# Deeper rings in a graph network on one core, and row normalisation moved to GpSimd in the first dense stage

## What was changed

- The moments stage gets 8 query buffers (before 2), 4 buffers for the edge attributes (before 3), and a ring of 16 units for the rows (before 8). The next query is loaded after `parted` (the comparison) and no longer after `counted`. ScalarE compares three units ahead. All gathers of source rows are issued here, and VectorE takes the statistics of 24 of the 33 units of them here, which before came after the first dense stage.
- In the first dense stage GpSimd normalises the tiles that VectorE normalised, and issues a gather of destination rows after each unit.
- In the first edge stage VectorE normalises the destination rows (three tiles a unit, ReLU left to the later copy), ScalarE the source rows alone, four units ahead (before two).
- The other dense stages get rings of 12 units, in which `pre_n`, `n` and `h_new` are one buffer. All dense stages turn into two PSUM buffers, two units ahead, with four buffers for the turned rows.

```diff
+DEEP_RING = 12
...
+        def source_stats(dve, u):
+
+            dve.wait_ge(src_got[u % RING], 16 * J * (u // RING + 1))
+            for t in range(u * J, u * J + J):
+                last = nc.vector.bn_stats(edge_stats[:, t:t + 1], src_h[:, t:t + 1])
+            last.then_inc(e_seen, 1)
...
-        BESIDE_MOMENTS = 7 * E_TILES // 10
-        ASK_RING, E_RING = 2, 3
+        BESIDE_MOMENTS = E_TILES + EDGE_UNITS - RING
+        ASK_RING, E_RING, X_RING = 8, 4, 16
+        STATS_EVERY, STATS_LAG, STATS_BESIDE = 4, 20, 24
...
                 for u in range(0, DENSE_UNITS, 2):
                     sp.wait_ge(x_seen, min(u + 2, DENSE_UNITS))
-                    load(u + RING)
+                    load(u + X_RING)
                     if u % ASK_EVERY == 2 and u >= 6:
                         v = u // ASK_EVERY - 1
-                        sp.wait_ge(counted, v + 1)
+                        sp.wait_ge(parted, v + 1)
                         load_query(v + ASK_RING)
...
+                for v in range(3):
+                    take_sides(v)
                 for v in range(EDGE_UNITS):
-                    act.wait_ge(q_loaded[v % ASK_RING], 32 * (v // ASK_RING + 1))
-                    nc.scalar.activation(side[v % ASK_RING][0:RANK_TILES, :], query[v % ASK_RING][:], ACTF.Sign, bias=tile_bias[:]).then_inc(sided, 1)
-                    if v:
-                        edges_out(v - 1)
-                edges_out(EDGE_UNITS - 1)
+                    edges_out(v)
+                    take_sides(v + 3)
...
+            deep = not edge and not norm
+            R = DEEP_RING if deep else RING
...
+                pre_n, h_new = (n, n) if deep else (ring("pre_n"), ring("h_new"))
+                turns = 1 if edge else 2
+                h_ts = 2 * turns
...
-                NORM_AHEAD = 2 if edge else 4
+                NORM_AHEAD = 4
...
+                    def norm_pool(u):
+
+                        i, k = u // R, u % R
+                        pool.wait_ge(in_loaded[k // 2], IN * (i + 1))
+                        wait(pool, diff_done, u - R + 1)
+                        mean, rstd = unit_of(moment[:, MEAN], u), unit_of(moment[:, RSTD], u)
+                        for j in range(pool_tiles(k)):
+                            last = nc.gpsimd.tensor_scalar(h[:, k, j:j + 1, :], h_in[:, k, j:j + 1, :], mean[:, j:j + 1], rstd[:, j:j + 1],
+                                                           ALU.subtract, ALU.mult)
+                        last.then_inc(normed_rows, 1)
+
+                    tasks = list(pool_work(pool)) if pool_work is not None else []
+                    if norm:
+                        for u in range(units):
+                            norm_pool(u)
+                            if u >= NORM_AHEAD and tasks:
+                                tasks.pop(0)()
...
                     def norm_edges(i, k):
...
-                        for first, source, dest in ((0, v_in, v), (E_TILES, h_in, h)):
-                            shift, rstd = (unit_of(edge_moment[:, m, first:first + E_TILES], u) for m in (SHIFT, RSTD))
-                            for j in range(J):
-                                last = nc.scalar.activation(dest[:, k, j:j + 1, :], source[:, k, j:j + 1, :], ACTF.Relu,
-                                                            bias=shift[:, j:j + 1], scale=rstd[:, j:j + 1])
+                        shift, rstd = (unit_of(edge_moment[:, m, 0:E_TILES], u) for m in (SHIFT, RSTD))
+                        for j in range(J):
+                            last = nc.scalar.activation(v[:, k, j:j + 1, :], v_in[:, k, j:j + 1, :], ACTF.Relu,
+                                                        bias=shift[:, j:j + 1], scale=rstd[:, j:j + 1])
...
+                    def norm_dve_edges(i, k):
...
+                        for j in range(J):
+                            last = nc.vector.tensor_scalar(h[:, k, j:j + 1, :], h_in[:, k, j:j + 1, :], rstd[:, j:j + 1], shift[:, j:j + 1],
+                                                           ALU.mult, ALU.add)
+                        last.then_inc(normed_rows, 1)
```

More of the change, by code:

```diff
@@ L61, in wait, with each_unit @@
     eng.wait_ge(sem, value)
-def each_unit(eng, units, body):
-    whole = units // RING
-    for k in range(min(RING, units)):
+def each_unit(eng, units, body, ring=RING):
+    whole = units // ring
+    for k in range(min(ring, units)):
         body(0, k)
@@ L70, in each_unit, with ahead, width, exists @@
         with eng.Fori(1, whole - 1) as i:
-            for k in range(RING):
+            for k in range(ring):
                 body(i, k)
[L73 to L89, removed]
+    for u in range(max(ring, ring * (whole - 1)), units):
+        body(u // ring, u % ring)
+def ahead(i, k, d, ring=RING):
+    return i + (k + d) // ring, (k + d) % ring
+def width(i, k, units, ring=RING):
+    return 1 if isinstance(i, int) and ring * i + k == units - 1 else 2
+def exists(i, k, units, ring=RING):
+    return not isinstance(i, int) or 0 <= ring * i + k < units
 def build(nc, x, src_col, dst_col, dst_next_col, dst_tile, dst_tile_before, dst_back, dst_back_after, src_tab, rank_tab,
@@ L101, in dense_rows, with rows @@
     def dense_rows(table, first=0):
-        def rows(i, k, w):
-            u = RING * i + k
+        def rows(u, w):
             start = LAST_DENSE_ROW if isinstance(u, int) and first + u == DENSE_UNITS - 1 else (first + u) * U
@@ L163, in build @@
         dst_h = sb("dst_h", [P, E_TILES, C])
-        got_x_src, got_x_dst = sem("got_x_src"), sem("got_x_dst")
+        src_got = [sem(f"src_got{k}") for k in range(RING)]
+        got_x_dst = sem("got_x_dst")
         got_h = [sem(f"got_h{i}") for i in range(ROUNDS - 1)]
@@ L307, in pool_round1 @@
         def pool_round1(pool):
-            yield from gather(src_h, x, src_idx, got_x_src)
+            for t, task in enumerate(gather(src_h, x, src_idx, None, [src_got[t // J % RING] for t in range(E_TILES)])):
+                u = t // J
+                if t % J == 0 and u >= RING:
+                    yield lambda u=u: pool.wait_ge(src_got[u % RING], 16 * J * (u // RING))
+                yield task
             yield from gather(dst_h, x, dst_safe, got_x_dst)
-            yield lambda: pool.wait_ge(got_x_src, ALL_TILES)
             yield lambda: pool.wait_ge(got_x_dst, ALL_TILES)
-        BESIDE_MOMENTS = 7 * E_TILES // 10
-        ASK_RING, E_RING = 2, 3
+        BESIDE_MOMENTS = E_TILES + EDGE_UNITS - RING
+        ASK_RING, E_RING, X_RING = 8, 4, 16
+        STATS_EVERY, STATS_LAG, STATS_BESIDE = 4, 20, 24
         E_SLOTS = [len(range(k, EDGE_UNITS, E_RING)) for k in range(E_RING)]
@@ L319, in build @@
         with phase() as st:
-            x_rows = sb("x_rows", [P, RING, U * C // P], stack=st)
+            x_rows = sb("x_rows", [P, X_RING, U * C // P], stack=st)
             x_stats = sb("x_stats", [P, DENSE_UNITS * J, 6], stack=st)
-            x_loaded = [sem(f"x_loaded{k}", st) for k in range(0, RING, 2)]
+            x_loaded = [sem(f"x_loaded{k}", st) for k in range(0, X_RING, 2)]
             x_seen, x_step, x_rooted, x_scaled = (sem(n, st) for n in ("x_seen", "x_step", "x_rooted", "x_scaled"))
@@ L365, in _ @@
                     load_query(v)
+                for u in range(RING, X_RING, 2):
+                    load(u)
                 for u in range(0, DENSE_UNITS, 2):
                     sp.wait_ge(x_seen, min(u + 2, DENSE_UNITS))
-                    load(u + RING)
+                    load(u + X_RING)
                     if u % ASK_EVERY == 2 and u >= 6:
                         v = u // ASK_EVERY - 1
-                        sp.wait_ge(counted, v + 1)
+                        sp.wait_ge(parted, v + 1)
                         load_query(v + ASK_RING)
@@ L387, in project @@
                     pe.wait_ge(e_loaded[v % E_RING], 16 * (v // E_RING + 1))
-                    wait(pe, e_copied, v - 1)
+                    wait(pe, e_copied, v)
                     for j in range(J):
@@ L468, in _ @@
                         back_tasks[u]()
+                    if u % STATS_EVERY == 0 and 0 <= u - STATS_LAG < STATS_EVERY * STATS_BESIDE:
+                        source_stats(dve, (u - STATS_LAG) // STATS_EVERY)
                 dve.wait_ge(x_seen, DENSE_UNITS)
@@ L568, in gru_phase @@
                 x_in = ring("x_in") if x_source is not None else None
-                rz, pre_n, n, diff, h_new = ring("rz", 2 * C), ring("pre_n"), ring("n"), ring("diff"), ring("h_new")
-                h_t = [sb(f"{name}_h_t{k}", [C + 1, U], stack=st) for k in range(2)]
+                rz, n, diff = ring("rz", 2 * C), ring("n"), ring("diff")
+                pre_n, h_new = (n, n) if deep else (ring("pre_n"), ring("h_new"))
+                turns = 1 if edge else 2
+                h_ts = 2 * turns
+                h_t = [sb(f"{name}_h_t{k}", [C + 1, U], stack=st) for k in range(h_ts)]
                 if edge:
@@ L573, in gru_phase @@
                     v = ring("v_normed") if edge_norm else v_in
```

(103 more changed lines are left out.)

141 lines of the change are left out of this document (74 added, 67 removed).

## The computation

```python
h = jnp.maximum(_layernorm(x), 0.0)
# layer 0: three rounds of
m = h @ weight[i]
agg = segment_sum(m[src], dst)
h = gru_cell(agg, h, w_ih, w_hh, b_ih, b_hh)   # r, z = sigmoid; n = tanh(i_n + r * h_n)
                                               # h = (1 - z) * n + z * h
x = x + h
# layer 1: attention over the edges on relu(layernorm(x)), 8 heads
score = exp(clip(sum(K[src] * Q[dst] / sqrt(12) * E), -5, 5))
x = x + segment_sum(V[src] * score, dst) / (segment_sum(score, dst) + 1e-6)
```

## Baseline

| | us |
|---|---|
| time, median of 3 runs | 2144.82 (2140.8 to 2147.19) |
| time of the profiled execution | 2138.47 |
| its span in the trace | 2136.7 |
| TensorE busy | 1530.4 (72%) |
| VectorE busy | 1404.0 (66%) |
| ScalarE busy | 979.6 (46%) |
| GpSimd busy | 774.5 (36%) |

### One profiled run, no edit

One profiled execution on the slowest core, in us unless ns is written; L12 is line 12 of the kernel. 1 busy time (PEld: TensorE's weight loads), 2 busy tenths in 40 slices (PEclk: granted clock), 3 DMA queues, 4 the chain that ended last, 5 costly groups with the idle time before them and its releaser, 6 DMA issues. The chain is left out here.

```text
span 2136.7 us, 28079 instructions
## 1 busy us (share of the span) xinstructions
PE 1530.4 (72%) x6458; PEld 1113.8 (52%) x6458; DVE 1404.0 (66%) x3211; ACT 979.6 (46%) x2047; POOL 774.5 (36%) x704
## 2 busy tenths in 40 slices
PE   2454448999933666659899969788399788358885
PEld 1222225666622444436666658666278566247774
DVE  3222247999994333337889957699668699856664
ACT  0111117888833333435666623266333356245552
POOL 4700007773000000007750000188500388577775
PEclk9855558999967777779999989899789899655565
DMA  4644425665412111115654445478546488523220
GB/s 123 156 127 122 122 81 150 176 173 157 142 47 83 67 63 60 59 43 150 176 167 148 147 132 170 135 209 235 141 159 213 153 230 235 159 56 83 64 72 24
DMA packets 218956, 278.20 MB, mean 130 GB/s; under 512 B 27687, under 2 KB 183049, under 8 KB 218879
## 3 DMA queue, kind: packets, MB, share of 16 engines
q1 hardware_dynamic: 188255, 234.49, 35.5%
q0 software_dynamic: 22176, 33.12, 7.1%
q10 hardware_dynamic: 8448, 9.74, 1.5%
HBM read 171.52 MB, written 87.25 MB: 121 GB/s over the span
## 5 line engine op out<-in xcount | busy, mean ns | idle before, releaser
L179 POOL DMA_INDIRECT src_h<-h_table,src_row x198 | 237.5, 1199 | 791.3 <-POOLq L141 731.6
L708 PE MATMUL all_gates<-w_h,all_h_t 97*128 97x288 f32 x1572 | 427.3, 408 | 0.0
L708 PEld LDWEIGHTS all_gates<-w_h,all_h_t 97*128 97x128 f32 x1572 | 279.3, 191 | 56.6
L708 PE MATMUL edge_gates<-w_h,edge_h_t 97*128 97x288 f32 x594 | 225.0, 465 | 0.0
L712 PE MATMUL edge_gates<-w_f,edge_agg_t 97*128 97x288 f32 x594 | 220.3, 457 | 0.0
L768 ACT ACTIVATE all_rz<-all_gates 128x576 f32<-128x576 f32 x262 | 170.4, 650 | 104.1 <-PE all_gates L708 99.3
L768 ACT ACTIVATE edge_rz<-edge_gates 128x576 f32<-128x576 f32 x99 | 64.4, 650 | 301.6 <-PE edge_gates L712 299.0
L179 POOL DMA_INDIRECT src_h<-in_x,src_idx x99 | 98.2, 992 | 263.5 <-POOLq L141 209.3
L179 POOL DMA_INDIRECT dst_h<-x_edge,dst_row_idx x99 | 122.6, 1238 | 183.6 <-POOLq L141 153.7
L812 DVE TENSOR_TENSOR_SCAN edge_agg_t<-edge_goes_on,edge_agg_t,edge_agg_ps 96x384 f32<-96x384 f32 x99 | 99.4, 1004 | 111.7 <-PE edge_agg_ps L692 111.1
L379 PE MATMUL apart<-side,tile_step 102*126 102x384 f32 x66 | 54.1, 924 | 145.8 <-ACT side L535 145.8
(11 more groups left out here) (212 smaller groups left out, 3409.9 us busy)
## 6 DMA issues: line engine op xcount, KB each, us to landing
h_table<-all_h_new SPq DMA_DIRECT2D x130, 288.0 KB, 2.3
x_rows<-in_x SPq DMA_DIRECT2D x65, 288.0 KB
all_h_in<-in_x SPq DMA_DIRECT2D x65, 288.0 KB
all_h_in<-h_table SPq DMA_DIRECT2D x65, 288.0 KB
edge_v_in<-src_h SPq DMA_DIRECT2D x48, 288.0 KB
edge_goes_on<-goes_on SPq DMA_DIRECT2D x48, 288.0 KB
all3b_h_in<-h_table SPq DMA_DIRECT2D x33, 288.0 KB
all3b_x_in<-in_x SPq DMA_DIRECT2D x33, 288.0 KB
```

The source lines that it names most:

```text
L179: yield lambda t=t: nc.gpsimd.indirect_dma_start(dest[:, t] if len(dest.shape) == 3 else dest[:, t:t + 1], None, table, bass.IndirectOffse ...
L708: last = nc.tensor.matmul(gates[par][:, j, 0:G3], h_t[par][:, P * j:P * (j + 1)], w_h[:], start=True, stop=True)
```

## Timing with the edit

The kernel now needs 11.1% less time.

The kernel takes 1904.62 us (median of 4 runs, 1899.67 to 1906.96) against 2142.81 us before on the same chip: a ratio of 0.8887 with a 95% interval of 0.8858 to 0.8916. The span of the profiled execution is 1904.1 us.

A forecast was written before the change was run, and what follows sets the result against it. The prediction took the kernel as a chain of stages with barriers between them and added the stages' savings: 95 + 15 + 150 + 5 + 20 = 285 us less. It stated 1862 us, range 1795 to 1935.

The forecast's parts named there:

- Moments stage: In the moments stage, more buffers and earlier loads take ScalarE's query wait off the path: 5 to 5.5 us a step, 95 us less.
- Sums over gathered source rows: At the start of the first edge stage: these sums move into the moments stage, worth some 15 us.
- First edge stage: A normalisation lead of four, split over two engines, ends TensorE's wait for normalised rows: about 4.2 us a unit, near 150 us less.
- First dense stage: Normalisations leave full VectorE, but ScalarE and TensorE follow closely and GpSimd needs about 2 us a unit: only 5 us less.
- strongest way to a slower end: In the first dense stage, GpSimd normalises near 2 us a tile for 196 tiles, giving about 2200 us; slower had chance 0.02.
- Deep rings: In the four other dense parts, as the prediction counted them, deep rings take some 20 us of load waits away.

## Looking back

### Why the prediction was right, and where its sum was off

The main cause of the gain is that two stages no longer pay a round trip in each unit: the moments stage a load of a query (147 us less with the set-up), the first edge stage a normalisation (154 us less). Undoing the first alone (two query buffers) cost 108 us of stage time and brought the kernel to 2014.91 us; undoing the second alone (a lead of two units) cost 134 us and brought it to 2038.4 us. The prediction's terms add up to 285 us less, which gives 1859.8 us and not quite the 1862 us that it states. The 1862 us missed the measured 1904.62 us by 43 us, inside the range of 1795 to 1935, and that is luck in part: errors of both signs cancelled. Had the moments stage gained only the 95 us that the prediction gave it, the kernel would have come to about 1957 us, outside the range.

- **Moments stage: right in mechanism, mis-sized.** The prediction took the wait for the query off the path and let TensorE's own work (about 4.5 us a step) or the transfers set a pace of 5 to 5.5 us for each of the 33 query steps, 95 us less. The comparisons of the queries, the first line before the change and the second after it (duration in ns as least, median and most; first and last start in us), now take 125.8 / 33 = 3.8 us a step instead of 8.2:

```profile
L379 PE MATMUL apart<-side,tile_step x66: 847/873/1008, 37.1 to 308.1; 102*126 102x384 f32 x66
L397 PE MATMUL apart<-side,tile_step x66: 486/845/1008, 35.5 to 161.3; 102*126 102x384 f32 x66
```

Both limits were sized too slow. The transfers reached 313 GB/s with a DMA share of 1.05, where no window of before passed 237 GB/s. TensorE was busy 106.46 of the 120 us from 40 to 160, 3.4 us a step: the granted clock rose from 0.5 to 0.66, so more of its work ran at 2.4 GHz.
- **Sums over gathered source rows: right.** The prediction gave 15 us for moving them from the start of the first edge stage into the moments stage. The time from the last turn of the first dense stage to the first turn of the edge stage, where they stood, fell from 59.0 to 47.8 us, 11.2 less.
- **First edge stage: right.** Predicted 150 us less by a lead of four, measured 153.7. TensorE runs there at a granted clock of 1.00 instead of 0.74, as its pauses between units are gone; with the lead of two put back, the clock was 0.74 again.
- **First dense stage: the step that failed.** The prediction gave GpSimd about 2 us a unit for a gather of 1.1 us and 1.5 normalisations, which leaves 0.6 us for a normalisation, a price that no row of before has, and expected 5 us less. From first to last turn the stage went from 274.9 to 342.5 us, 67.6 more. A normalisation on GpSimd took 965 ns on the mean (692 at the median, up to 1902) where VectorE takes 323 ns. With the gather of 1165 ns and its gap that makes 2.78 us of work a unit against about 2.1 us of the old pace; even at the 692 ns it would be 2.4 us. The prediction named GpSimd's normalising as the strongest way to a slower end, but only at near 2 us a tile; half of that was enough to hold the stage. Its price for that end, about 2200 us, does not come out of its own figures either: 196 tiles of 2 us and 99 gathers of 1.1 us make some 500 us, 225 more than the old stage and so a kernel near 2100 us.
- **A second limit that I did not see.** The same stage also turns two units ahead now, which takes a unit from the lead of the normalisation. The four combinations, first to last turn in us, and under them the lines that they are read from (before the change, the change, one turn ahead alone, VectorE alone, both):

```
                          turn two ahead    turn one ahead
GpSimd normalises              342.5             345.1
VectorE normalises             334.2             275.5
```

```profile
L688 PE MATMUL all_turn<-ident,all_x_normed x393: 270/273/447, 326.4 to 601.3; 128*96 128x128 f32 x197
L736 PE MATMUL all_turn<-ident,all_x_normed x393: 270/273/422, 179.1 to 521.6; 128*96 128x128 f32 x197
L736 PE MATMUL all_turn<-ident,all_x_normed x393: 270/273/422, 180.0 to 525.1; 128*96 128x128 f32 x197
L731 PE MATMUL all_turn<-ident,all_x_normed x393: 270/273/449, 180.4 to 514.6; 128*96 128x128 f32 x197
L731 PE MATMUL all_turn<-ident,all_x_normed x393: 270/273/450, 180.6 to 456.1; 128*96 128x128 f32 x197
```

Either alone holds the stage at 334 us or more; only taking both away gives 275.5 us and a kernel of 1846.19 us, 58 us faster than the change. A single undo showed next to nothing: with VectorE normalising again the kernel took 1897.25 us, with one turn buffer again 1913.99 us.

- **Deep rings: right in one of three places.** The prediction counted 20 us from "four other dense parts"; there are three. The second dense stage gained 29.0, of which 19.1 stay with one turn buffer and so come from the rings. Both parts of the third lost 17.2 and 21.2 us, with one turn buffer just as with two, so that the rings and their shared buffer are what is left of the change there. What grew is not the dense work but GpSimd's stream of 99 gathers beside it, by 18.3 us in the first part and 22.2 us in the second. The gathers' first and last starts, before and after, in the first part and then in the second:

```profile
L179 POOL DMA_INDIRECT src_h<-h_table,src_row x99: 940/1312/2071, 1378.1 to 1531.7; - x99
L180 POOL DMA_INDIRECT src_h<-h_table,src_row x99: 946/1395/3403, 1104.1 to 1276.0; - x99
L179 POOL DMA_INDIRECT dst_h<-x_edge,dst_row_idx x99: 940/1299/2072, 1686.3 to 1837.8; - x99
L180 POOL DMA_INDIRECT dst_h<-x_edge,dst_row_idx x99: 947/1397/3770, 1429.4 to 1603.1; - x99
```

In the second dense stage the gathers stretched too (from 141.7 to 162.0 us), but there the dense work outlasts them. The end of the first part in the timelines, first before the change:

```profile
1524.35 0.68 ACT L730 ACTIVATE all3a_n<-all3a_pre_n 128x576 f32<-128x576 f32 x1 [2.76 <-DVE all3a_pre_n L834]
...
1531.70 0.94 POOL L179 DMA_INDIRECT src_h<-h_table,src_row  x1 [0.30 <-issue]
```

and after it:

```profile
1242.89 0.68 ACT L781 ACTIVATE all3a_n<-all3a_n 128x576 f32<-128x576 f32 x1 [3.03 <-DVE all3a_n L888]
...
1276.00 0.95 POOL L180 DMA_INDIRECT src_h<-h_table,src_row  x1 [0.30 <-issue]
...
1295.52 0.87 PE L736 MATMUL edge_turn<-ident,edge_h_in 128*96 128x128 f32 x3 [56.96 <-DMA edge_goes_on<-goes_on]
```

The last tanh is followed by 7 us of gathers before and by 33 us after, in which TensorE is idle. During the dense work itself GpSimd got through fewer gathers (mean time in ns, idle before), before from 1385 to 1525 us, after from 1110 to 1240 us:

```profile
L179 POOL DMA_INDIRECT src_h<-h_table,src_row x89 | 114.6, 1288 | 27.1 <-issue 27.1
```

```profile
L180 POOL DMA_INDIRECT src_h<-h_table,src_row x69 | 111.4, 1615 | 21.0 <-issue 21.0
```

69 instead of 89 gathers beside the same 565 matmuls: the dense part got shorter and each gather longer. The durations point to VectorE: gathers that met no VectorE operation with two SBUF inputs took 0.94 to 0.95 us in both kernels, and of those that start in these windows 29 of 68 took 2 us or more after, against 6 of 88 before. The DMA share of the two windows is the same, 0.75 before and 0.76 after. No run took the VectorE operations away, so this stays argued.

### What to carry to other kernels

Look for a wait that comes once in every unit: a second buffer or a longer lead removes it for the whole stage, and here that was worth some 150 us in each of two stages. Before giving work to an idle engine, add up what that engine then does in one unit with its own durations, as they are beside the work that will run next to it, and count the units of lead that every other move in the same stage uses up: two limits of equal length hide each other from single undos. A stage that also waits for a background stream of gathers gains nothing from faster dense work once the gathers end last, and loses when that work stretches them.

### What the runs showed of the hardware

- The same `tensor_scalar` on 128x96 float32 took 323 ns on VectorE and 675 ns at best on GpSimd (692 at the median, up to 1902). The Trainium skill, page "GPSIMD Engine Reference", section "4.1 Engine selection", calls GpSimd roughly at line rate for operations with one input; here it took more than twice VectorE's time even at its fastest. Only this one small shape was run, so a fixed cost of each instruction and a rate per element are not told apart.
- GpSimd's long normalisations stand beside VectorE operations with two SBUF inputs. In the timeline of after, one normalisation while VectorE was idle, and two beside pair operations:

```profile
402.67 0.69 POOL L710 TENSOR_SCALAR all_x_normed<-all_h_in,x_moment 128x96 f32<-128x96 f32 x1
...
408.85 0.74 DVE L906 TENSOR_TENSOR all_diff<-all_rz,all_diff 128x576 f32<-128x576 f32 x1
409.21 2.60 POOL L710 TENSOR_SCALAR all_x_normed<-all_h_in,x_moment 128x96 f32<-128x96 f32 x2
...
409.92 0.75 DVE L926 TENSOR_TENSOR all_h_new<-all_n,all_diff 128x576 f32<-128x576 f32 x1
```

The Trainium skill, page "SBUF — State Buffer", section "SBUF: two separate sides", says that a VectorE operation with two SBUF inputs and a GpSimd operation that reads SBUF exclude each other for a whole instruction. These lines agree with it: the two took 2.60 us together instead of 1.38. So does the whole stage: of the 196 normalisations, the 66 that start while VectorE is in such an operation have a median of 1.50 us, the other 130 one of 0.69 us, and the 15 that overlap only VectorE's product of the gates, which has one input in PSUM and one in SBUF, took 0.68 to 0.69 us. VectorE's own operations are less held: the blend of a pair took 813 ns on the mean from 200 to 450 us of after, against 747 ns before. No run took VectorE's operations away to show it by itself.

- The DMA engines moved 300 to 313 GB/s over two windows of 50 us in the moments stage, where no window of the kernel before passed 237 GB/s.
